# The late layers of a graph network on one core: passing and edge tiles take new places in the period, the products move ahead of the message passing, and the root is formed in the exponential's table set

## The chip, the cores and the metric

The kernel runs on one core of one Trainium2 chip. The metric is the device time of one execution in microseconds, given as the median of three runs. Engines are named as in the profile: PE is TensorE (PEld its weight loads), DVE is VectorE, ACT is ScalarE, POOL is GpSimd, SP is SyncE.

## What is computed

The input is x (8 batches, 1024 nodes, 64 channels) and a sparse symmetric graph of 1024 x 1024 zeros and ones. Four layers follow each other, each added to x and normalised over the channels:

```python
x = _layernorm(x + L0(x, adj, Wh, bh, W_out, b_out))      # 8 attention heads and an output attention
x = _layernorm(x + L1(x, adj, embedding, weight, bias))   # Chebyshev graph convolution, 3 orders
x = _layernorm(x + L2(x, adj, value, W1, b1, W2, b2, 0))  # 3 steps of message passing
x = _layernorm(x + L3(x, adj, W, a))                      # graph attention over the edges

def _layernorm(x, eps=1e-05):
    m, v = mean(x), var(x)                  # over the channels
    return (x - m) / sqrt(v + eps)
# L1: out = sum over orders k and embedding dims d of emb[n, d] * ((T_k(A) x) @ weight[d, k]) + bias
# L2, three times: v = relu([v, A v] @ W1 + b1) @ W2 + b2
# L3: softmax over m of leaky_relu(src[n] + dst[m]) where adj > 0.5, times h, then elu
```

## The kernel before

There are two programs in a row: `attention_stream` (L0) and `late_layers` (L1, L2, L3). The change touches only `late_layers`, which begins at about 1878 us.

Batches are taken in four pairs. Time is cut into periods of `SLOTS` = 22 slots, and the order of the instructions on each engine is written out by hand: every engine runs the loop `for slot in range(END)` and, in each slot, issues its share of what is due there, in the order of the lines. A slot has no length of its own. It is only an order, and each engine goes on as soon as its semaphores allow. In period p pair p is in the Chebyshev layer (`cheb_pair`), pair p-1 in message passing (`passing_pair`) and pair p-2 in the edge attention (`edge_pair`). So periods 0 to 5 hold: Chebyshev alone; Chebyshev and passing; all three, twice; passing and edges; edges alone.

*Chebyshev.* In slot 0 TensorE transposes x of the pair (`turn_x`, L817), in 1 and 2 it multiplies by the graph (`first_order`, L825), in 3 it turns the result back (`turn_first`, L834), in 4 and 5 it multiplies again (`second_order`, L842). From slot `PRODUCTS` = 6 on, one `products` a slot (L850, 12 matmul records on L863) fills one of two wide PSUM slots, and VectorE accumulates it into x with eight dependent steps (`accumulate`, L1085, L1095).

*Message passing.* From slot `PASSING` = 6 on there are four slots a step, for three steps: two halves of `effects` (L875, 16 records on L881), `hiddens` (L884), `news` (L898). ScalarE evicts effects and hidden values (L1240, L1245), VectorE writes the new v (`take_news`, L1104), and the next step's effects need both halves of it.

*Edge attention.* `turn_edge_x`, `edge_values`, `edge_scores` prepare a pair in slots 0 to 2 of its period. Then a tile a slot goes through a pipeline: `raise_tile` (ACT, L1283) three slots ahead, `maximum` (DVE, L1119) two ahead, `exponent` (ACT, L1292) one ahead, then `turn_tile` (PE, L938, 8 transposes into two thin banks), whose halves are copied by DVE (L1131) and ACT (L1280; in the last period both by DVE). Every second tile a `mixing` (L946) and a slot later a `back` (L958) follow. Sixteen tiles make a pair, the first at slot `TILES_FROM` = 5.

*Banks.* All thin PSUM results rotate over four banks in the order of TensorE's program (`thin_bank`, L755): each new result waits until the reader of the result four places before it has let go.

*Norms.* A norm is spread over three slots by `norm_from`: `centre` (DVE, L1022: a sum and a subtraction), then `square` (ACT) and `variance` (DVE, L1032), then `root` (ACT, L1202, Sqrt) and `scale` (DVE, L1040: a reciprocal and a product). Kind 1 closes the Chebyshev layer of a pair (from slot 21), kind 2 its message passing (from slot 17), kind 3 a single batch's edge layer (ten slots after the first tile's slot for the even batch, eight more for the odd one).

Within a slot TensorE's order is: edge preparation, `turn_tile`, message passing, Chebyshev orders, `mixing` and `back`, and `products` last. VectorE's is: tile copy, `take_news`, Chebyshev evictions, `maximum`, `take_back`, `scale`, `variance`, `accumulate`, `finish`, `centre`.

Of the kernel before, what the change touches and what calls it, by code (L numbers as in the profile page):

```python
# [26 lines left out]
B = 8  # L27
# [4 lines left out]
NT = N // P  # L32
# [5 lines left out]
STEPS = 3  # L38
# [560 lines left out]
def late_layers(nc, k, x_cur, out, embedding, weight, bias, value, W1, b1, W2, b2, W, a):  # L599

    SLOTS = 22
    PRODUCTS, PASSING, TILES_FROM = 6, 6, 5
# [18 lines left out]

    def edge_step(slot):
        e, j = divmod(slot - 2 * SLOTS - TILES_FROM + 3, SLOTS)
        return (e, j - 3) if 0 <= e < PAIRS else (None, 0)
# [3 lines left out]
    norm_from.update({SLOTS * (p + 1) + PASSING + 4 * STEPS - 1: (2, p) for p in range(PAIRS)})  # L628
    norm_from.update({SLOTS * (U // 2 + 2) + TILES_FROM + 10 + U % 2 * NT: (3, U) for U in range(B)})
# [6 lines left out]
    with ExitStack() as local:  # L636
# [3 lines left out]
        def sem(name):  # L640
            return local.enter_context(nc.semaphore(f"la_{name}"))
# [39 lines left out]
        summed, centred, squared, varied, rooted, inverted = (sem(name) for name in (  # L681
            "summed", "centred", "squared", "varied", "rooted", "inverted"))
# [71 lines left out]
        def _(pe):  # L754
# [151 lines left out]
            def turn_edge_x(e):  # L906
                pe.wait_ge(normed[2], e + 1)
                for half in range(2):
                    bank, full = thin_bank("x4", e, half)
                    for t in range(TPH):  # L910
                        last = pe.transpose(bank[:, at(0, t, P)], x_tile(e, half * TPH + t), k["ident"][:, :])
                    last.then_inc(full, 1)
# [54 lines left out]
            for slot in range(END):  # L967
                period, s = divmod(slot, SLOTS)
                c, m, prepared = cheb_pair(period), passing_pair(period), edge_pair(period)
                (e, j), part = edge_step(slot), s - PASSING  # L970
                if period == 0 and s == 1:
                    turn_embedding()
                if period == 0 and s == 3:
                    node_bias()
                    passing_weights()
                if period == 0 and s == 7:
                    later_weights()
                    turn_edge_weights()
                if period == 0 and s == 9:
                    score_weights()  # L980
                if prepared is not None and s == 0:
                    turn_edge_x(prepared)
                if prepared is not None and s == 1:
                    edge_values(prepared)
                if prepared is not None and s == 2:
                    edge_scores(prepared)
                if e is not None and 0 <= j < TILES:
                    turn_tile(TILES * e + j)
                if m is not None and 0 <= part < 4 * STEPS:
                    r = part // 4  # L990
                    if part == 0:
                        states(m)
                    if part % 4 < 2:
                        effects(m, r, part % 4)
                    elif part % 4 == 2:
                        hiddens(m, r)
                    else:
                        news(m, r)
                if c is not None and s == 0:
                    turn_x(c)  # L1000
                if c is not None and s in (1, 2):
                    first_order(c, s - 1)
                if c is not None and s == 3:
                    turn_first(c)
                if c is not None and s in (4, 5):
                    second_order(c, s - 4)
                if e is not None and 2 <= j <= TILES and j % 2 == 0:
                    mixing(QUARTERS * e + j // 2 - 1)
                if e is not None and 3 <= j <= TILES + 1 and j % 2 == 1:
                    back(QUARTERS * e + j // 2 - 1)  # L1010
                if c is not None and s >= PRODUCTS:
                    products(c, s - PRODUCTS)

        @block.vector
        def _(dve):
# [24 lines left out]
            def scale(kind, n):  # L1040
                i = norm_at[kind, n]
                X, (_, _, root), _ = norm_places(kind, n, i)
                dve.wait_ge(rooted, i + 1)
                dve.reciprocal(root, root).then_inc(inverted, 1)
                dve.wait_ge(inverted, i + 1)
                dve.tensor_tensor(X, X, rows_of(root), ALU.mult).then_inc(normed[kind], 1)  # L1046
# [111 lines left out]
            for slot in range(END):  # L1158
                period, s = divmod(slot, SLOTS)
                c, m, prepared = cheb_pair(period), passing_pair(period), edge_pair(period)  # L1160
                (e, j), part = edge_step(slot), s - PASSING
# [11 lines left out]
                if m is not None and 0 <= part < 4 * STEPS and part % 4 == 3:  # L1173
                    take_news(m, part // 4)
# [6 lines left out]
                if e is not None and 3 <= j <= TILES + 1 and j % 2 == 1:  # L1181
                    take_back(QUARTERS * e + j // 2 - 1)
# [4 lines left out]
                if c is not None and s >= PRODUCTS:  # L1187
                    accumulate(c, s - PRODUCTS)
# [6 lines left out]
        def _(act):  # L1195
# [6 lines left out]
            def root(kind, n):  # L1202
                i = norm_at[kind, n]
                _, (_, variance, place), _ = norm_places(kind, n, i)
                act.wait_ge(varied, 2 * i + 2)
                act.activation(place, variance, ACT.Sqrt).then_inc(rooted, 1)
# [102 lines left out]

            for n in range(TPH):  # L1310
                take_graph(n)
# [4 lines left out]
            for slot in range(END):  # L1316
                period, s = divmod(slot, SLOTS)
                c, m, prepared = cheb_pair(period), passing_pair(period), edge_pair(period)
                (e, j), part = edge_step(slot), s - PASSING
# [6 lines left out]
                if e is not None and e < PAIRS - 1 and 0 <= j < TILES:  # L1326
                    take_tile(TILES * e + j)
                if slot - 1 in norm_from:
                    square(*norm_from[slot - 1])
                if slot - 2 in norm_from:  # L1330
                    root(*norm_from[slot - 2])
                if prepared is not None and s == 0:
                    take_edge_x(prepared)
                if prepared is not None and s == 1:
                    take_edge_values(prepared)
                if prepared is not None and s == 2:
                    take_edge_scores(prepared)
                if m is not None and 0 <= part < 4 * STEPS:
                    r = part // 4
                    if part == 0:  # L1340
                        take_states(m)
                    if part % 4 < 2:
                        take_effects(m, r, part % 4)
                    elif part % 4 == 2:
                        take_hiddens(m, r)
                if c is not None and s == 0:
                    take_x(c)
                if c is not None and s in (1, 2):
                    take_first(c, s - 1)
# [8 lines left out]
        def _(pool):  # L1358
# [35 lines left out]
            for slot in range(END):  # L1394
                period, s = divmod(slot, SLOTS)
                c, m, part = cheb_pair(period), passing_pair(period), s - PASSING
# [4 lines left out]
                if m is not None and 0 <= part < 4 * (STEPS - 1) and part % 4 == 2:  # L1401
                    keep(m, part // 4)
# [39 lines left out]
```

## Time and profile before

| | us |
|---|---|
| median of 3 runs | 2717.05 (2715.38 to 2717.62) |
| the profiled execution | 2715.27 |
| its span, first to last instruction | 2713.5 |
| TensorE busy in the span | 2582.7 (95%) |
| VectorE busy | 2099.2 (77%) |
| ScalarE busy | 1731.6 (64%) |
| GpSimd busy | 1411.3 (52%) |

The shares of the whole span are led by the attention stream, which the change does not touch. The late layers have to be read by themselves, period by period. The rows further down do that. In them a start is in us from the start of the span, "x16" is a number of instructions, a bracket or a part behind the last bar is the idle time of the engine just before, with what ended it, and PEclk is the mean granted TensorE clock as a share of the full one.

### The profile page before, as it was taken

What the parts mean: (1) busy time and instruction counts of PE and PEld (TensorE: products, weight loads), DVE (VectorE), ACT (ScalarE), POOL (GpSimd) and SP (SyncE); (2) the same over time, 40 slices, a digit from 0 to 9 for tenths busy, and PEclk for the clock granted to TensorE, in tenths of its full rate; (3) what the DMA queues carried; (4) which work ended last, traced back from release to release, by engine and by line L of the source; (5) the groups of instructions that cost most, each with busy time, mean ns of one, the idle gap of its engine ahead of it and who ended that gap; (6) DMA issues with size and microseconds to landing.
All of it is one profiled execution on the core that took longest, in us unless ns stands there. A gap on an engine that the chain in (4) does not pass through costs nothing. (4 is left out here: it accounts for less than half of the span.)

```text
span 2713.5 us, 37626 instructions
## 1 busy us (share of the span) xinstructions
PE 2582.7 (95%) x13467; PEld 1328.9 (49%) x13467; DVE 2099.2 (77%) x3220; ACT 1731.6 (64%) x3103; POOL 1411.3 (52%) x382
## 2 busy tenths in 40 slices
PE   7999999999999999999999999998999898997876
PEld 4554555455455545545555455555443444444544
DVE  7898898898888988988989889885744356357347
ACT  5777777777777777777777777775011343443666
POOL 6776777677777767767767777664410000000000
PEclk9999999999999999999999999999999999999898
DMA  4000000000000000000000000001000000000000
GB/s 110 13 9 13 9 9 13 9 9 13 9 9 13 9 13 9 9 13 13 9 13 12 9 13 10 12 5 28 1 0 1 0 1 5 4 1 4 5 8 9
DMA packets 106638, 30.49 MB, mean 11 GB/s; under 512 B 96151, under 2 KB 97239, under 8 KB 106455
## 3 DMA queue, kind: packets, MB, share of 16 engines
q1 hardware_dynamic: 106454, 28.08, 5.0%
q8 instruction: 112, 1.84, 0.4%
q14 instruction: 72, 0.58, 0.1%
HBM read 25.70 MB, written 2.36 MB: 10 GB/s over the span
## 5 line engine op out<-in xcount | busy, mean ns | idle before, releaser
L591 POOL TENSOR_SCALAR st_floor_l<-st_tiles 128x1024 bf16<-128x1024 f32 x288 | 1305.6, 4533 | 523.1 <-DVE st_tiles L409 523.1
L504 ACT ACTIVATE st_weights_t<-st_turn 128x512 f32<-128x512 f32 x1152 | 625.0, 599 | 423.6 <-PE st_turn L318 423.5
L409 DVE TENSOR_TENSOR st_tiles<-st_S,graph 128x1024 f32<-128x1024 f32 x576 | 703.4, 1221 | 165.0 <-PE st_S L309 163.0
L497 ACT ACTIVATE st_tiles<-st_tiles,st_neg_max 128x1024 f32<-128x1024 f32 x576 | 666.2, 1157 | 10.7 <-DVE st_neg_max L422 10.4
L318 PEld LDWEIGHTS st_turn<-ident,st_tiles 128*128 128x128 f32 x4608 | 492.9, 141 | 257.9 <-issue 129.6
L318 PE MATMUL st_turn<-ident,st_tiles 128*128 128x128 f32 x4608 | 579.2, 278 | 5.7 <-ACT st_tiles L497 4.6
L309 PE MATMUL st_S<-st_x_t,st_q 64*128 64x512 f32 x2048 | 510.1, 615 | 1.9 <-ACT st_q L510 1.2
L332 PE MATMUL st_mix<-st_weights_t,x_cur 128*64 128x512 f32 x2048 | 495.9, 605 | 0.0
L422 DVE CUSTOM_DVE_ANT_0 st_tiles<-st_tiles,st_floor_e 128x1024 f32<-128x1024 f32 x288 | 352.6, 1224 | 7.6
L422 DVE CUSTOM_DVE_ANT_0 st_tiles<-st_tiles,st_floor_l 128x1024 f32<-128x1024 f32 x288 | 351.1, 1219 | 0.0
L1095 DVE SCALAR_TENSOR_TENSOR x_cur<-la_wide,la_emb,x_cur 128x128 f32<-128x128 f32 x512 | 178.9, 351 | 172.4 <-PE la_wide L863 156.3
L332 PEld LDWEIGHTS st_mix<-st_weights_t,x_cur 128*64 128x64 f32 x2048 | 124.2, 136 | 329.8 <-issue 315.9
L309 PEld LDWEIGHTS st_S<-st_x_t,st_q 64*128 64x128 f32 x2048 | 176.1, 186 | 168.3 <-issue 148.1
L414 DVE TENSOR_SCALAR st_floor_e<-st_tiles 128x1024 bf16<-128x1024 f32 x288 | 199.8, 694 | 9.6
L863 PE MATMUL la_wide<-la_w,la_order 64*128 64x512 f32 x768 | 188.3, 625 | 9.3 <-DVE x_cur L1095 8.5
L881 PE MATMUL la_thin<-la_graph_t,la_v 128*128 128x512 f32 x384 | 169.6, 594 | 1.9 <-DVE graph L1131 1.7
L1387 POOL COPY la_odd<-la_hidden 64x512 f32<-64x512 f32 x16 | 13.2, 826 | 278.5 <-ACT la_hidden L1252 278.0
L1371 POOL COPY la_v<-x_cur 128x1024 f32<-128x1024 f32 x4 | 4.1, 1036 | 283.9 <-DVE x_cur L1046 283.9
L863 PEld LDWEIGHTS la_wide<-la_w,la_order 64*128 64x128 f32 x768 | 71.4, 192 | 102.9 <-issue 80.2
L497 ACT ACTIVATION_READ_ACCUMULATOR st_tiles<-st_tiles,st_neg_max 128x1 f32 x576 | 119.9, 208 | 0.0
L943 PE MATMUL la_thin<-ident,graph 128*128 128x128 f32 x512 | 76.4, 294 | 39.8 <-ACT graph L1295 34.2
L881 PEld LDWEIGHTS la_thin<-la_graph_t,la_v 128*128 128x128 f32 x384 | 71.0, 190 | 86.9 <-issue 84.8
(167 smaller groups left out, 2169.5 us busy)
## 6 DMA issues: line engine op xcount, KB each, us to landing
st_scale<-st_scratch SPq DMA_DIRECT2D x128, 128.0 KB, 3.2
graph<-in_adj SPq DMA_DIRECT2D x8, 512.0 KB, 8.4
x_cur<-in_x SPq DMA_DIRECT2D x8, 256.0 KB, 4.7
out<-x_cur SPq DMA_DIRECT2D x8, 256.0 KB, 2.6
la_w<-in_L_gnn_weight SPq DMA_DIRECT2D x6, 256.0 KB, 4.4
st_scratch<-st_row_inv SPq DMA_DIRECT2D x64, 4.0 KB
st_head_w<-in_L_gnn_Wh SPq DMA_DIRECT2D x2, 256.0 KB, 3.8
st_out_w<-in_L_gnn_W_out SPq DMA_DIRECT2D x1, 256.0 KB, 11.2
```

The source lines that it names most:

```text
L309: last = pe.matmul(S[:, slot, at(0, half, HALF)], q[rows, u % 2, at(0, i, P)], xs[rows, :], start=True, stop=True)
L318: last = pe.transpose(bank[:, at(0, j, P)], tiles[:, t % RING, at(0, g * TPH + j, P)], k["ident"][:, :])
L332: last = pe.matmul(mix[half * C:(half + 1) * C, :], value, weights_t[:, u % 2, m, at(0, half, HALF)], start=m == 0, stop=m == NT - 1)
L409: dve.tensor_tensor(tiles[:, t % RING, :], S[:, slot, :], k["graph"][:, i, :], ALU.mult).then_inc(taken[slot], 1)
L414: dve.tensor_scalar(floor_e[:, p % 2, :], tiles[:, early(p) % RING, :], 0.0, NEG_HEADS, ALU.is_equal, ALU.mult).then_inc(floor_e_in, 1)
L422: dve.tensor_tensor_reduce(tiles[:, t % RING, :], tiles[:, t % RING, :], floor[:, p % 2, :], -1.0, BIG, ALU.add, ALU.min, neg_max[:, u % 4 ...
L497: act.activation(tiles[:, t % RING, :], tiles[:, t % RING, :], ACT.Exp, bias=neg_max[:, u % 4, i:i + 1], scale=-1.0, accum_out=row_sum[:, ...
L504: act.activation(weights_t[:, u % 2, g * TPH:(g + 1) * TPH, at(0, i, P)], bank.rearrange("p (t n) -> p t n", t=TPH), ACT.Copy).then_inc(fr ...
L591: pool.tensor_scalar(floor_l[:, p % 2, :], tiles[:, late(p) % RING, :], 0.0, NEG_HEADS, ALU.is_equal, ALU.mult).then_inc(floor_l_in, 1)
L863: last = pe.matmul(bank[:, q, :], orders[order][rows, at(0, t, P)], w[rows, order, at(0, d_half, HALF)], start=order == 0, stop=order == O ...
L881: last = pe.matmul(bank, v[:, m, 0:P], graph_t[:, m, at(0, half, HALF)], start=m == 0, stop=m == NT - 1)
L1095: last = dve.scalar_tensor_tensor(out=acc, in0=banks[:, :, at(0, j, C)], scalar=emb[:, t, d:d + 1], in1=acc, op0=ALU.mult, op1=ALU.add)
```

## The change

Places: passing takes five slots a step, the second of them without passing work (effects, nothing, effects, hidden, news); tiles start at slot 7 of a period, edge preparation at slot 2; the norm that closes passing starts at slot 20, the norm of an even batch at the ninth slot after the first tile's. Order in a slot on TensorE: tile transposes, edge preparation, products, passing, the rest. On VectorE the accumulation goes behind the tile copy, and `take_back` behind scale and variance. On ScalarE the norm's square and root go behind the evictions of edge preparation, passing and Chebyshev orders. Root: Sqrt and a reciprocal become Ln and Exp(-0.5 ...), both on ScalarE, and a table set that holds Ln and Exp is loaded once at the start of the late layers.

```diff
-    PRODUCTS, PASSING, TILES_FROM = 6, 6, 5
+    PRODUCTS, PASSING, TILES_FROM, PREPARE = 6, 6, 7, 2
...
+    def passing_part(s):
+        r, i = divmod(s - PASSING, 5)
+        return (r, ("effects", None, "effects", "hidden", "news")[i], i // 2) if 0 <= r < STEPS else (None, None, None)
...
-    norm_from.update({SLOTS * (p + 1) + PASSING + 4 * STEPS - 1: (2, p) for p in range(PAIRS)})
-    norm_from.update({SLOTS * (U // 2 + 2) + TILES_FROM + 10 + U % 2 * NT: (3, U) for U in range(B)})
+    norm_from.update({SLOTS * (p + 1) + PASSING + 5 * STEPS - 1: (2, p) for p in range(PAIRS)})
+    norm_from.update({SLOTS * (U // 2 + 2) + TILES_FROM + (18 if U % 2 else 9): (3, U) for U in range(B)})
...
         @block.tensor
-                if prepared is not None and s == 0:
-                    turn_edge_x(prepared)
-                if prepared is not None and s == 1:
-                    edge_values(prepared)
-                if prepared is not None and s == 2:
-                    edge_scores(prepared)
                 if e is not None and 0 <= j < TILES:
                     turn_tile(TILES * e + j)
-                if m is not None and 0 <= part < 4 * STEPS:
...
+                if prepared is not None and s == PREPARE:
+                    turn_edge_x(prepared)
+                if prepared is not None and s == PREPARE + 1:
+                    edge_values(prepared)
+                if prepared is not None and s == PREPARE + 2:
+                    edge_scores(prepared)
+                if c is not None and s >= PRODUCTS:
+                    products(c, s - PRODUCTS)
+                if m is not None and s == PASSING:
+                    states(m)
+                if m is not None and part == "effects":
+                    effects(m, r, half)
+                if m is not None and part == "hidden":
+                    hiddens(m, r)
+                if m is not None and part == "news":
+                    news(m, r)
...
-                if c is not None and s >= PRODUCTS:
-                    products(c, s - PRODUCTS)
...
         @block.vector
                 dve.wait_ge(rooted, i + 1)
-                dve.reciprocal(root, root).then_inc(inverted, 1)
-                dve.wait_ge(inverted, i + 1)
                 dve.tensor_tensor(X, X, rows_of(root), ALU.mult).then_inc(normed[kind], 1)
...
-                if m is not None and 0 <= part < 4 * STEPS and part % 4 == 3:
-                    take_news(m, part // 4)
+                if c is not None and s >= PRODUCTS:
+                    accumulate(c, s - PRODUCTS)
+                if m is not None and part == "news":
+                    take_news(m, r)
...
-                if e is not None and 3 <= j <= TILES + 1 and j % 2 == 1:
-                    take_back(QUARTERS * e + j // 2 - 1)
                 if slot - 2 in norm_from:
                     scale(*norm_from[slot - 2])
                 if slot - 1 in norm_from:
                     variance(*norm_from[slot - 1])
-                if c is not None and s >= PRODUCTS:
-                    accumulate(c, s - PRODUCTS)
+                if e is not None and 3 <= j <= TILES + 1 and j % 2 == 1:
+                    take_back(QUARTERS * e + j // 2 - 1)
...
         @block.scalar
                 act.wait_ge(varied, 2 * i + 2)
-                act.activation(place, variance, ACT.Sqrt).then_inc(rooted, 1)
+                act.activation(place, variance, ACT.Ln).then_inc(logged, 1)
+                act.wait_ge(logged, i + 1)
+                act.activation(place, place, ACT.Exp, scale=-0.5).then_inc(rooted, 1)
...
+            act.preload_act_table_set("natural_log_exp_and_others")
             for n in range(TPH):
                 take_graph(n)
...
-                if slot - 1 in norm_from:
-                    square(*norm_from[slot - 1])
-                if slot - 2 in norm_from:
-                    root(*norm_from[slot - 2])
...
                 if c is not None and s in (1, 2):
                     take_first(c, s - 1)
+                if slot - 1 in norm_from:
+                    square(*norm_from[slot - 1])
+                if slot - 2 in norm_from:
+                    root(*norm_from[slot - 2])
```

On GpSimd only the slots of `keep` follow those of the hidden values.

## Rows read from the trace of the kernel before

**Rows 1.** Busy time by stretch, P1 to P5: length, then busy (instructions) of each engine, PEclk

```profile
1974.65:2112.01 137.36, 131.30 (x458) 58.30 (x457) 62.76 (x153) 18.19 (x30) 11.50 (x13) 0.99 0.00 1
2112.01:2306.26 194.25, 175.15 (x783) 91.67 (x781) 98.06 (x221) 77.13 (x117) 13.28 (x13) 0.96 0.01 2
2306.26:2500.05 193.79, 174.76 (x779) 91.49 (x777) 102.01 (x228) 81.43 (x123) 13.27 (x13) 0.96 0.01 3
2500.05:2627.04 126.99, 105.32 (x514) 64.64 (x512) 59.26 (x107) 77.40 (x118) 9.15 (x12) 0.88 0.02 5
2627.04:2713.50 86.46, 49.77 (x342) 36.07 (x340) 55.17 (x105) 56.79 (x82) 0.00 (x0) 0.81 0.04 10
```

**Rows 2.** TensorE's longest wait in P2: who waited for whom, us, times, longest

```profile
PE la_thin L962 <- DVE graph L1131: 5.6, 3, 3.7
```

**Rows 3.** TensorE's waits on ScalarE's exponent, in P4 and then in P5

```profile
PE la_thin L943 <- ACT graph L1295: 11.2, 3, 8.3
...
PE la_thin L943 <- ACT graph L1295: 23.0, 9, 11.4
```

**Rows 4.** The chain of waits in the late layers: start, length, what

```profile
2029.77 1.98 PE la_thin L903 x16
...
2169.44 1.02 PE la_thin L943 x8
...
2206.22 2.78 PE la_wide L863 x12
2210.02 6.87 PE la_thin L881 x16
2216.89 1.88 PE la_thin L954 x16
...
2531.33 6.87 PE la_thin L881 x16
```

**Rows 5.** Timeline of the seam between P1 and P2

```profile
2091.06 1.42 DVE L1116 TENSOR_TENSOR x_cur<-la_thin,x_cur 128x512 f32<-128x512 f32 x2
...
2092.79 3.05 DVE L1095 SCALAR_TENSOR_TENSOR x_cur<-la_wide,la_emb,x_cur 128x128 f32<-128x128 f32 x8 [0.31 <-PE la_wide L863]
...
2095.76 1.21 DVE L1027 TENSOR_REDUCE la_total<-x_cur 128x16 f32<-128x1024 f32 x1
...
2099.35 1.22 DVE L1036 TENSOR_REDUCE la_var<-la_tmp 128x16 f32<-128x1024 f32 x1 [1.12 <-ACT la_tmp L1200]
...
2103.79 7.36 PE L863 MATMUL la_wide<-la_w,la_order 64*128 64x512 f32 x24 [5.05 <-DVE x_cur L1095]
...
2118.61 3.75 PE L919 MATMUL la_thin<-la_w,la_x_pairs 128*128 128x128 f32 x16 [5.57 <-ACT la_x_pairs L1258]
```

**Rows 6.** Groups by line from 1960 us on: shape, count | busy us, mean ns | idle before

```profile
L1123 DVE CUSTOM_DVE_ANT_0 graph<-graph,la_mask 128x1024 f32<-128x1024 f32 x64 | 80.3, 1255 | 8.8 <-ACT graph L1289 8.5
...
L1295 ACT ACTIVATE graph<-graph,la_neg_max 128x1024 f32<-128x1024 f32 x64 | 73.0, 1140 | 22.0 <-DVE la_neg_max L1123 21.8
...
L1131 DVE COPY graph<-la_thin 128x512 f32<-128x512 f32 x80 | 53.8, 687 | 35.3 <-PE la_thin L943 34.5
...
L1206 ACT ACT_TABLE_LOAD x11 | 14.1, 1283 | 0.2
...
L1206 ACT ACTIVATE la_std<-la_var 128x16 f32<-128x16 f32 (+1 forms) x16 | 3.4, 213 | 4.2 <-DVE la_var L1038 4.1
```

**Rows 7.** ScalarE's groups by line in P5: what was loaded, count | busy, mean | idle before

```profile
L1206 ACT ACT_TABLE_LOAD x3 | 3.8, 1283 | 0.1
L1302 ACT ACTIVATE la_mixed<-la_thin 128x256 f32<-128x256 f32 x9 | 3.5, 385 | 16.2 <-PE la_thin L954 16.2
L1295 ACT ACTIVATION_READ_ACCUMULATOR graph<-graph,la_neg_max 128x1 f32 x16 | 3.0, 188 | 0.0
L1295 ACT ACT_TABLE_LOAD x2 | 2.6, 1283 | 0.0
...
L1308 ACT ACT_TABLE_LOAD x1 | 1.3, 1283 | 0.0
```

## What the change does to the time

> **What bounds the kernel now.** I read the mean busy time per stretch first, cut at the places where a period of the late layers begins [rows 1]. The attention stream ahead of them is not touched, so only these stretches can move. I call them P1 to P5: P1 is the window that starts at 1974.65, P5 the one that starts at 2627.04. P0, ahead of them, holds Chebyshev work alone. In P1, P2 and P3 TensorE is busy 131.3 of 137.4, 175.2 of 194.3 and 174.8 of 193.8 us: it is the bound, with 6 to 19 us of idle time in each, and a granted clock of 0.96 in P2 and P3 says that some of the busy time ran at the lower of its two levels (1.2 instead of 2.4 GHz). In P4 it is busy 105.3 of 127.0, in P5 49.8 of 86.5.
>
> Next, who ended TensorE's waits. In P2 it is VectorE's copy of a turned tile [rows 2], and at the seam to P2 the accumulation (5.05 us) and ScalarE's eviction of the edge features (5.57 us) [rows 5]. In P4 and P5 it is the exponent on ScalarE [rows 3]: 11.2 and 23.0 us. The chain of waits confirms it: nearly all its pieces in P1 to P3 are products [rows 4]. So the kernel is bound by TensorE's work plus what it loses where two periods meet, and at the end by ScalarE.
>
> **Part 1, the new places, P1 to P3.** Nothing is removed from TensorE. A slot now has tile transposes, products, then message passing; a round of passing takes five slots (effects, none, effects, hidden, news) instead of four; tiles start two slots later. At the lines' durations [rows 4] a slot's TensorE work is 1.0 (tile) + 2.8 (products) + 1.9 (mixing) or 0.5 (back, by count a quarter of a mixing) + 6.9, 0, 6.9, 1.9 (hiddens, put at the length of the news) or 2.0 us. VectorE needs 0.69 (tile copy) + 3.05 (accumulation of eight steps) + 1.3 (maximum) + 0.5 (back, two operations smaller than a copy) = 5.5, ScalarE 1.33 (exponent, 1.14 and 0.19 to read out its sum) + 0.7 (a copy of VectorE's shape) + 1.14 (raise, of the exponent's shape and put at its length) + up to 1.4 (two evictions) = 4.6 at most [rows 5 to 7]. Only the empty slot (4.3 to 5.7) is near VectorE's 5.5, and 12 us slots stand on both sides of it. As long as the waits reach back a whole slot, the middle of a period runs at TensorE's pace. They do: the exponent issued in slot j is of tile j+1, the maximum of j+2, the raise of j+3. What is queued behind the accumulation now is the update of v and the maximum; the next effects wait for the update. With t the end of the products of a news slot, VectorE ends the update at t+3.1+1.4 = 4.5; TensorE does news (1.98), back or mixing (0.5, 1.9), a tile (1.0) and products (2.78) first and arrives at 6.2 or more. Hidden.
>
> What isn't hidden is the four thin banks in rotation. After a news slot, the second half of the next tile reuses the bank of the first news half, free at t+3.1+0.7+0.1 = 3.9; with a back ahead of it TensorE is there at 2.9. That is 1.0 us twice a period, nothing where a mixing stands there. Where an even image finishes (tile slot 9), four operations of a copy's shape (finish and centre, 2.8 us) behind ScalarE's two push VectorE's tile copy to 6.9 us after the slot, against 6.05: 0.9 us.
>
> The seam, in the same way, t being the end of products 14. VectorE: accumulation 3.2, update 4.6, maximum 5.9, back 6.35, centring of the second-to-last norm (1.21 and as much again) 8.85, tile copy 9.45, accumulation 12.5, variance (1.22 and a short scaling) 13.95, the other norm's centring 16.45, tile copy 17.1. TensorE: news, back, tile, products, mixing, tile, transposes of x to 11.0. Then, between two tiled periods, the back of slot 0 takes the bank of the tile of its own slot, which VectorE frees at 17.2: 6.2 us of waiting. At the seam P1 to P2, without tiles, only the edge transposes wait for the scaled norm (17.1, one first-order half of 6.9 us ahead of them): 4.5 us. After the 5.05 us wait of before, two products took 7.36 us, not 5.56 [rows 5, 4]: 1.9 us for the lower clock. I add 2.0 to each long wait.
>
> TensorE's work in P2 lies between its busy time 175.2 and that less the whole clock deficit, 0.04 x 194 = 7.8, so 167.4. I take 170 for P2 and for P3, since part of the deficit fell on idle time. P1: 131.3 less its deficit of 1.4 and 1.0 for the eight edge transposes that its window holds (as a tile's) = 128.9, no long wait, so **-8.5**. P2: 170 - 2.4 (last mixing and one back go to the next period) + 4.5 + 2.0 + 2.0 + 0.9 + 0.5 (first-order waits as now) = 177.5, **-16.8**. P3: 170 + 6.2 + 2.0 + 2.9 + 0.5 = 181.6, **-12.2**.
>
> **Part 2, P4.** Passing now starts a slot ahead of the tiles. Before, the first effects stood behind a tile whose exponent TensorE waited 8.3 us for [rows 3], and began 31 us after the edge transposes (2531 against 2500) [rows 4, 1]; now they follow the edge scores, some 9.5 us after them: -21.5. Against that: the last mixing of the pair before comes into P4 and waits for its tile's copy (17.2 against 10.6), 6.6 us, and with its own work and a back 9.5; three empty slots at ScalarE's pace of 3.4 us (1.33 + 0.7 + 1.14 and half a mixing's eviction), 10; the lower clock after two waits, 3; and a shorter end, where passing covers two tiles more, -5.5. Sum **-4.5**, between -12 and +4.
>
> **Part 3, one table set.** Eleven loads of 1283 ns stand before the root [rows 6], and each has its counterpart where Exp returns, as P5 shows (three against two and one) [rows 7]; all go, against one at the start. In P2 to P4 most lie beside products. In P5 ScalarE is the bound: 1.14 + 0.19 + 1.14 + 0.38 = 2.85 us a tile, and six loads lie there [rows 7]. Five are on its path: 6.4 us, the last is behind a variance all but 0.4 us. The root becomes two ScalarE instructions, 0.21 each (a logarithm shows in no row; the nearest is the root itself [rows 6]), and VectorE loses a reciprocal of about the same length: zero, within 0.3 a norm either way. The middle finish, one slot earlier and behind no load, gives 2.5 more. **-8.9**, between -6.4 and -11. The load at the start pushes the first graph evictions by 0.4 us in P0: **+0.4**, from 0 to 1.3.
>
> By the Trainium skill, ScalarE: Activation LUTs, section What ACT_TABLE_LOAD costs, each switch costs a drain of some 1380 ns beside the load's 1283. The rows do not agree: ScalarE sat idle 0.2 us in all before eleven loads [rows 6]. With that drain on five loads the sum would fall by another 6.9 us; it stands below as a rival.
>
> **The sum.** -8.5 - 16.8 - 12.2 - 4.5 - 8.9 + 0.4 = -50.5. The profiled execution took 2715.27 us (span 2713.5), so 2664.8 for it; the median of the runs is 1.8 us above, so I forecast **2667**. Its own bounds: if the seams hide and P4 gives 12, 2650; if the work of P2 and P3 is 175 and P4 loses 4, 2685.
>
> **The rivals.** *Late accumulations.* In the short slots VectorE may stay one accumulation (3.05 us) behind, and the rotating banks hand it to TensorE. About four such slots in each of P2 and P3: 8 x 3.05 = 24, so 2691. For it: today's waits end on that very copy [rows 2]. Against: 12 us slots in between, in which VectorE catches up.
>
> *Slower: the tile chain turns serial.* Products 2.78, accumulation 3.05, maximum 1.3, exponent 1.33 and transposes 1.0 are 9.4 us in one slot; if a tile's maximum and exponent fell into the slot of its transposes, each of about 11 short slots (mean 6.2) in P2 and in P3 would cost 3.2 more: +70, so 2737. It decides as soon as the maximum is not one whole slot ahead; by the order of the queues it is.
>
> *The set does not serve all.* If Prelu or Square were not in the new set, each tile would cost two loads, 2.57 us. No row shows that set; today both run beside either set without a load of their own. 16 x 2.57 = 41 in P5 and up to 15 in P4: 2708 to 2723.
>
> *The drain exists.* 6.9 less: 2660.
>
> **How the numbers follow.** Forecast 0.68, late accumulations 0.22, drain 0.04, serial chain 0.03, set 0.03. The range 2650 to 2692 takes in the forecast's bounds, the drain and the middle of the late accumulations. A measurement here tells 0.2% (5.4 us) from no change. Faster: 0.68 + 0.22 + 0.04 = 0.94; same 0.02, slower 0.04 from the last two.
>
> **What would show it.** Right: P2 near 178, P3 near 182; one TensorE wait of some 6 us at the back of slot 0 ended by the tile copy and one of some 4.5 us ahead of the first edge transposes; a single table load in the late layers; P5 under 80. Wrong in part 1: many waits of 1 to 3 us on the tile copy in the middle of P2. Wrong in part 2: first effects of P4 still 30 us after the edge transposes. Wrong in part 3: more than one load, or 1.4 us of idle time that vanishes with each.

## The result and the profile after

| | before | after |
|---|---|---|
| median, us | 2716.70 | 2673.63 (2671.66 to 2675.90) |
| ratio | | 0.9842, 95% interval 0.9825 to 0.9859 |
| span of the profiled execution | 2713.5 | 2669.9 |

The change made the kernel 43 us faster. The forecast was 2667, in a range of 2650 to 2692. These are the same stretches as in [rows 1], each cut where the first transposes of its period begin (the transposes of x up to P3, the edge transposes for P4 and P5), so a line has the length, each engine's busy time and the granted clock. The first line is P0, which [rows 1] leave out.

```profile
1890.47:1982.06 91.59, 82.00 (x308) 35.91 (x308) 59.64 (x148) 8.90 (x19) 32.11 (x9) 0.94 0.01 1
1982.06:2110.68 128.62, 128.37 (x451) 56.83 (x449) 56.65 (x145) 17.23 (x29) 11.50 (x13) 1.00 0.00 1
2110.68:2285.36 174.68, 167.99 (x763) 86.98 (x762) 98.67 (x219) 72.22 (x115) 13.41 (x13) 0.99 0.01 2
2285.36:2475.39 190.03, 175.73 (x806) 91.18 (x804) 109.98 (x242) 76.55 (x126) 13.40 (x13) 0.97 0.01 3
2475.39:2590.67 115.28, 103.37 (x514) 61.84 (x512) 51.36 (x92) 69.48 (x115) 9.16 (x12) 0.91 0.02 5
2590.67:2669.90 79.23, 49.93 (x342) 37.23 (x340) 54.46 (x102) 49.53 (x79) 0.00 (x0) 0.82 0.05 11
```

Five stretches are shorter and one is longer:

| | before | after | measured | forecast |
|---|---|---|---|---|
| ahead of P0 | 1889.40 | 1890.47 | +1.1 | 0 |
| P0 | 85.25 | 91.59 | +6.3 | +0.4 |
| P1 | 137.36 | 128.62 | -8.7 | -8.5 |
| P2 | 194.25 | 174.68 | -19.6 | -16.8 |
| P3 and P4 | 320.78 | 305.31 | -15.5 | -16.7 |
| P5 | 86.46 | 79.23 | -7.2 | -8.9 |
| sum | | | -43.6 | -50.5 |

P3 and P4 stand together because the forecast cut them behind the last tile and this table at the edge transposes. Of the 1.1 us ahead of P0, 0.8 is a later start of the late layers (1878.8 us instead of 1877.9); the load at the start, which the forecast put into P0, stands ahead of P0 by this cut and is in the other 0.2. In the profiles of the experiments below P0 begins anywhere from 1889.7 to 1892.3, so up to 2.6 us between two single times can come from ahead of P0, where the experiments change nothing but the table load. P1 is the clearest line. TensorE is busy 128.4 of 128.6 us at the full clock, so nothing but its own work is left there.

What TensorE still waits for in P3 and just behind it (who waited for whom, us, times, longest) takes the place of [rows 2], whose longest single wait was 3.7 us; the longest single wait of P2 before was the 5.57 us of [rows 5]:

```profile
PE la_thin L958 <- DVE graph L1131: 5.9, 1, 5.9
PE la_thin L966 <- DVE graph L1131: 5.5, 1, 5.5
PE la_thin L947 <- DVE x_cur L1116: 1.1, 1, 1.1
PE la_thin L947 <- DVE la_v L1110: 1.1, 1, 1.1
PE la_thin L947 <- DVE graph L1131: 0.7, 1, 0.7
```

Two long waits are left, one at either end of P3, and three short ones in the middle. L947 is the tile transposes, L966 the back, L958 the mixing. At the seam P1 to P2 the edge transposes (L915) wait for the scaled norm:

```profile
PE la_thin L915 <- DVE x_cur L1046: 3.9, 1, 3.9
```

The timeline of the seam P2 to P3 shows where the long wait there comes from:

```profile
2284.43 3.05 DVE L1095 SCALAR_TENSOR_TENSOR x_cur<-la_wide,la_emb,x_cur 128x128 f32<-128x128 f32 x8
...
2287.39 1.21 DVE L1038 TENSOR_REDUCE la_var<-la_tmp 128x16 f32<-128x1024 f32 x1
2288.64 0.17 DVE L1040 TENSOR_SCALAR la_var<-la_var 128x16 f32<-128x16 f32 x1
2288.72 1.21 DVE L1029 TENSOR_REDUCE la_total<-x_cur 128x16 f32<-128x1024 f32 x1
2289.97 1.22 DVE L1031 SCALAR_TENSOR_TENSOR x_cur<-la_total,x_cur 128x1024 f32<-128x1024 f32 x1
2291.11 0.68 DVE L1131 COPY graph<-la_thin 128x512 f32<-128x512 f32 x1
...
2291.94 1.08 PE L966 MATMUL la_thin<-dups,la_mixed 128*128 128x64 f32 x4 [5.55 <-DVE graph L1131]
```

VectorE does an accumulation, a variance and a centring in a row, and only then copies the last tile (2291.11). The back of that slot needs the bank which this copy frees.

The table loads of [rows 6, 7] are one:

```profile
L1208 ACT ACTIVATE la_std<-la_std 128x16 f32<-128x16 f32 (+1 forms) x20 | 4.3, 213 | 0.6
L1206 ACT ACTIVATE la_std<-la_var 128x16 f32<-128x16 f32 (+1 forms) x20 | 4.1, 207 | 16.6 <-DVE la_var L1040 16.5
L1312 ACT ACT_TABLE_LOAD x1 | 1.3, 1283 | 1.7 <-PEq L182 1.7
```

Twenty norms now take a logarithm (L1206, 207 ns) and an exponential (L1208, 213 ns) each, in place of a root of 213 ns and a reciprocal.

### The profile page after: what moved, and what is told of

Read it like the earlier page. It is cut to its first block and busy times, and to the rows that moved or that the text cites. A ratio compares the mean times of both kernels' runs of the same rounds, so it can differ in the third digit from the quotient of the medians.

```text
span 2669.9 us, 37603 instructions
## 1 busy us (share of the span) xinstructions
PE 2573.9 (96%) x13467; PEld 1321.5 (49%) x13467; DVE 2092.7 (78%) x3200; ACT 1705.4 (64%) x3101; POOL 1411.2 (53%) x382
## 5 line engine op out<-in xcount | busy, mean ns | idle before, releaser
L867 PE MATMUL la_wide<-la_w,la_order 64*128 64x512 f32 x768 | 181.0, 605 | 3.6 <-DVE x_cur L1095 3.0
L885 PE MATMUL la_thin<-la_graph_t,la_v 128*128 128x512 f32 x384 | 174.6, 609 | 0.0
L1244 ACT ACTIVATE la_even<-la_thin 64x512 f32<-64x512 f32 x24 | 14.2, 591 | 165.0 <-PE la_thin L885 165.0
L885 PEld LDWEIGHTS la_thin<-la_graph_t,la_v 128*128 128x128 f32 x384 | 72.8, 195 | 94.4 <-issue 92.9
L1297 ACT ACTIVATE graph<-graph,la_neg_max 128x1024 f32<-128x1024 f32 x64 | 73.0, 1141 | 65.8 <-DVE la_neg_max L1123 65.5
```

Source lines behind the costliest of these rows:

```text
L867: last = pe.matmul(bank[:, q, :], orders[order][rows, at(0, t, P)], w[rows, order, at(0, d_half, HALF)], start=order == 0, stop=order == O ...
L885: last = pe.matmul(bank, v[:, m, 0:P], graph_t[:, m, at(0, half, HALF)], start=m == 0, stop=m == NT - 1)
```

## Experiments

The columns of the table are the lengths of the stretches, cut as above, from one profiled execution each. The first four experiments ran on one chip, the next three on a second and the last two on a third; the kernel before ran beside each group, at medians of 2715.5 to 2717.5.

| kernel | P0 | P1 | P2 | P3 | P4 | P5 | median |
|---|---|---|---|---|---|---|---|
| before | 85.3 | 137.4 | 194.3 | 193.8 | 127.0 | 86.5 | 2716.70 |
| after | 91.6 | 128.6 | 174.7 | 190.0 | 115.3 | 79.2 | 2673.63 |
| norm first in P0 | 85.6 | 128.6 | 175.8 | 190.6 | 115.8 | 79.3 | 2668.32 |
| set alone | 87.0 | 137.6 | 194.7 | 193.9 | 123.3 | 79.7 | 2707.53 |
| places alone | 91.4 | 128.6 | 174.9 | 190.1 | 118.7 | 82.7 | 2678.29 |
| products last | 91.3 | 128.3 | 181.5 | 197.3 | 115.0 | 79.2 | 2685.43 |
| norm 1 later | 91.4 | 130.3 | 170.0 | 184.7 | 113.2 | 79.1 | 2661.37 |
| last tile on ScalarE | 91.3 | 128.6 | 176.2 | 180.7 | 111.5 | 76.8 | 2657.02 |
| all three | 87.1 | 130.3 | 170.0 | 177.7 | 120.5 | 76.5 | 2655.45 |
| the best | 85.6 | 130.3 | 170.0 | 181.0 | 111.5 | 76.8 | 2647.03 |
| P0 and last tile | 86.6 | 128.6 | 174.9 | 180.7 | 113.4 | 76.8 | 2654.14 |

### Why P0 grew: the norm first in period 0

The forecast did not have the growth of P0. This kernel undoes one part of the change, and only while the period is 0:

```diff
+                if period == 0 and slot - 1 in norm_from:
+                    square(*norm_from[slot - 1])
+                if period == 0 and slot - 2 in norm_from:
+                    root(*norm_from[slot - 2])
                 if e is not None and 0 <= j + 1 < TILES:
                     exponent(TILES * e + j + 1)
...
-                if slot - 1 in norm_from:
+                if period and slot - 1 in norm_from:
                     square(*norm_from[slot - 1])
-                if slot - 2 in norm_from:
+                if period and slot - 2 in norm_from:
                     root(*norm_from[slot - 2])
```

> The changed kernel, but in period 0 ScalarE issues the norm's square and root ahead of its evictions, as the kernel before did. Theory: P0 grew from 85.3 to 91.6 us because the squares and roots of the first norms now stand behind the evictions of the two first-order halves; VectorE, which waits for them, then copies the first-order result 6 us late and TensorE waits 5.96 instead of 0.79 us. So P0 near 85.3 again and 2667 (2673.6 - 6.3). Rival: the growth of P0 is the longer root (two ScalarE instructions instead of one): no change, 2673.

2668.32, ratio 0.9822 (0.9807 to 0.9836), and P0 at 85.6 us. The theory holds; the median fell by 5.3 us, since P2 to P4 came out 0.5 to 1.2 us longer each. In the kernel after, a square (L1200) of the second pair's norm stands behind an eviction (L1232) that has to wait for half a first-order product, and VectorE behind the square:

```profile
1899.58 0.60 ACT L1232 ACTIVATE la_order<-la_thin 128x512 f32<-128x512 f32 x1 [6.01 <-PE la_thin L835]
1900.07 1.05 ACT L1200 ACTIVATE la_tmp<-x_cur 128x1024 f32<-128x1024 f32 x1
1901.15 1.22 DVE L1038 TENSOR_REDUCE la_var<-la_tmp 128x16 f32<-128x1024 f32 x1 [11.57 <-ACT la_tmp L1200]
...
1914.92 1.28 DVE L1077 COPY la_first_nat<-la_thin 128x512 f32<-128x512 f32 x2
...
1915.74 2.05 PE L851 MATMUL la_thin<-la_graph_t,la_first_nat 128*128 128x512 f32 x2 [5.96 <-DVE la_first_nat L1077]
```

With the norm first, the same square comes 6.6 us earlier and the copy (L1077) is five us earlier:

```profile
1893.46 1.04 ACT L1200 ACTIVATE la_tmp<-x_cur 128x1024 f32<-128x1024 f32 x1
1894.54 1.22 DVE L1038 TENSOR_REDUCE la_var<-la_tmp 128x16 f32<-128x1024 f32 x1 [4.96 <-ACT la_tmp L1200]
...
1909.75 1.28 DVE L1077 COPY la_first_nat<-la_thin 128x512 f32<-128x512 f32 x2
...
1910.58 2.05 PE L851 MATMUL la_thin<-la_graph_t,la_first_nat 128*128 128x512 f32 x2 [0.79 <-DVE la_first_nat L1077]
```

The wait is 0.79 again instead of 5.96. The rest is clock: TensorE is busy 81.0 us in P0 here and 82.0 in the kernel after, at 0.98 against 0.94:

```profile
1890.47:1976.07 85.60, 81.03 (x308) 35.58 (x307) 59.54 (x148) 8.78 (x19) 32.24 (x9) 0.98 0.01 1
```

### The two halves of the change: the set alone, the places alone

The set alone is the kernel before with these lines:

```diff
-                act.activation(place, variance, ACT.Sqrt).then_inc(rooted, 1)
+                act.activation(place, variance, ACT.Ln).then_inc(logged, 1)
+                act.wait_ge(logged, i + 1)
+                act.activation(place, place, ACT.Exp, scale=-0.5).then_inc(rooted, 1)
...
-                dve.reciprocal(root, root).then_inc(inverted, 1)
-                dve.wait_ge(inverted, i + 1)
...
+            act.preload_act_table_set("natural_log_exp_and_others")
```

> The kernel before with the one table set alone (logarithm and exponential for the root, no reciprocal, one load at the start), every place and order as before. Theory: five loads of 1.28 us on the path of P5 go, 6.4 us, and P2 to P4 gain 0 to 2 us each: 2705 to 2711. Rival (each load also costs a drain that no row shows, 1.38 us): 7 us more, 2697 to 2704. Rival (the loads are hidden): 2717.

2707.53, ratio 0.9963 (0.9949 to 0.9978): 9 to 10 us, inside the theory's figures. P5 is 6.7 us shorter (five loads are 6.4), P4 3.7, P2 and P3 nothing. The rival with a drain asked for 7 us more, and P5 gives no more than about the loads themselves; that rival falls. P0 is 1.7 us longer, with nearly the same waits as before and TensorE busy 82.6 instead of 81.0 us at a clock of 0.96 instead of 0.98. So the longer root alone is not the 6.3 us of P0; the next kernel, with the old root and the new order, has 91.4.

The places alone are the kernel after with those lines undone.

> The changed kernel with the square root and the reciprocal as before (all table loads are back), all new places and orders kept. Theory: the two halves of the change add up, so P5 is 6.4 to 9 us longer and the rest as in the changed kernel: 2680 to 2683. Rival (with the new places the loads lie beside other work): 2674 to 2676. Rival (the gain of the places needs the free ScalarE): over 2690.

2678.29, ratio 0.9857 (0.9843 to 0.9872). P5 is 82.7 us here: the loads are worth 3.4 us with the new places and 6.7 with the old ones. So the truth lies between the theory and the first rival. With the new places part of the loads lies beside other work, and the two halves overlap: -10 for the set alone and -39 for the places alone make more than the -43 of both.

### The order in a slot: the products last

```diff
         @block.tensor
-                if c is not None and s >= PRODUCTS:
-                    products(c, s - PRODUCTS)
                 if m is not None and s == PASSING:
                     states(m)
...
                     back(QUARTERS * e + j // 2 - 1)
+                if c is not None and s >= PRODUCTS:
+                    products(c, s - PRODUCTS)
...
         @block.vector
-                if c is not None and s >= PRODUCTS:
-                    accumulate(c, s - PRODUCTS)
                 if m is not None and part == "news":
                     take_news(m, r)
...
                     take_back(QUARTERS * e + j // 2 - 1)
+                if c is not None and s >= PRODUCTS:
+                    accumulate(c, s - PRODUCTS)
```

> The changed kernel with the products at the end of a slot on TensorE and the accumulation behind the tile's other work on VectorE, as before; places, set and norm order kept. Theory: the places carry the gain of P2 and P3 and the order gives a part: tile copies stand behind an accumulation again (waits of 1.2 and 3.7 us as in the kernel before), the bank waits after the news (1.07, twice a period) go; P2 and P3 2 to 6 us longer each, P1, P4 and P5 unchanged: 2678 to 2686. Rival (the order is worth nothing): 2674. Rival (the order is what lets the middle run at TensorE's pace): P2 and P3 back near 190, over 2695.

2685.43, ratio 0.9879 (0.9862 to 0.9895). P2 and P3 are 6.8 and 7.3 us longer, P1, P4 and P5 as they were. So the order is worth about 12 us of the 43 by the medians, near the upper end of what was expected, and 14 by P2 and P3 in the two profiles. One of the four times was 2677.03, at a mean granted clock of 0.986 instead of 0.983; see the last section on that. TensorE's waits in P2 of this kernel:

```profile
PE la_thin L915 <- DVE x_cur L1046: 6.0, 1, 6.0
PE la_thin L958 <- DVE graph L1131: 3.3, 3, 1.2
PE la_thin L966 <- DVE graph L1131: 3.0, 3, 1.0
```

Six waits of about 1 us a period, on mixing and back, end on the tile copy; P3 has six as well. The seams wait longer too, 6.0, 6.6 and 6.7 us in place of 3.85, 5.55 and 5.91. This is the rival of the late accumulations, at a third of the price that the prediction gave it, and only where the products stand last. With the products first it does not occur.

### The seams: the norm of kind 1 a slot later, and the last tile on ScalarE

The first kernel starts the norm that closes the Chebyshev layer one slot later:

```diff
-    norm_from.update({SLOTS * p + SLOTS - 1: (1, p) for p in range(PAIRS)})
+    norm_from.update({SLOTS * p + SLOTS: (1, p) for p in range(PAIRS)})
```

> The changed kernel with the norm that closes the Chebyshev layer (kind 1) started one slot later, so that at a seam VectorE does its centring (2.45 us) behind the last tile's copy and behind the scaling of the passing norm. Theory: the waits at the seams are VectorE's queue. P1 to P2: 3.85 us ahead of the edge transposes falls to about 1 and the lower clock behind it goes, 4 to 5 us; P2 to P3: 5.55 becomes 3.1; P3 to P4: 5.91 becomes 3.5. Together 9 to 10: 2664. Rival: the second norm is needed in time for the next states, and its delay shows there: no gain or a loss, 2674 or more.

2661.37, ratio 0.9798 (0.9784 to 0.9813): 12 us off the kernel after, a little more than expected. The waits that were 3.85, 5.55 and 5.91 us:

```profile
PE la_thin L958 <- DVE graph L1131: 3.5, 1, 3.5
PE la_thin L966 <- DVE graph L1131: 3.2, 1, 3.2
PE la_thin L966 <- ACT la_mixed L1304: 2.3, 1, 2.3
...
PE la_thin L915 <- DVE x_cur L1046: 0.5, 1, 0.5
```

They are VectorE's queue: each is shorter by about the 2.45 us of a centring (3.4 at the edge transposes). The 2.3 us on `la_mixed` (L1304) are new: at the seam P3 to P4 the back now waits for ScalarE's eviction of the mixing, which stands behind a square. P1 is 1.7 us longer, by one wait of 1.6 us for the copy of the first-order result; the states are not delayed. The second kernel lets ScalarE copy both halves of a pair's last tile:

```diff
         @block.vector
-                    take_tile(TILES * e + j, 0)
+                    if e == PAIRS - 1 or j < TILES - 1:
+                        take_tile(TILES * e + j, 0)
...
         @block.scalar
                 if e is not None and e < PAIRS - 1 and 0 <= j < TILES:
+                    if j == TILES - 1:
+                        take_tile(TILES * e + j, 0)
                     take_tile(TILES * e + j)
```

> The changed kernel, but ScalarE copies both halves of the last tile of a pair (the first three pairs), so its bank no longer waits for VectorE. Theory: the 5.55 us wait of P2 to P3 is the bank of that tile's first half; it goes, with 1.5 to 2 us of lower clock behind it: 7 us. At P3 to P4 the wait of the last mixing (5.91) goes too, but the edge transposes then wait for the scaled norm about as long: 0 to 2. So 2664 to 2667. Rival: the wait is not for the bank but for the norms: 2673.

2657.02, ratio 0.9786 (0.9770 to 0.9802). P3 is 9.4 us shorter, so the wait was for the bank and not for the norms. Of the 9.4, 5.5 is idle time of TensorE and 3.9 its busy time, at a clock of 1.00 instead of 0.97. P4 and P5 gain 3.8 and 2.5 as well, more than expected, though the edge transposes of P4 now wait 5.4 us for the scaled norm, as foreseen:

```profile
PE la_thin L915 <- DVE x_cur L1046: 5.4, 1, 5.4
```

P4 and P5 gain by the clock. For almost the same instructions TensorE is busy 99.9 us instead of 103.4 in P4, and 47.2 instead of 49.9 in P5, at clocks of 0.96 and 0.86 instead of 0.91 and 0.82. The line is P5:

```profile
2578.22:2655.00 76.78, 47.20 (x342) 35.03 (x340) 54.40 (x104) 49.43 (x79) 0.00 (x0) 0.86 0.05 11
```

Why the clock is higher in P5, whose own instructions the edit does not touch, is not shown.

### All three edits, and two versions that leave a norm in its place

> The three edits together: norm first in period 0, kind 1 a slot later, both halves of a pair's last tile on ScalarE. Theory: the gains are at different places and add up: 6.3 in P0, 4.5 at P1 to P2, 7 at P2 to P3, 7 at P3 to P4 (there only both edits together free the edge transposes), so 2649. Rival (they share one cause and overlap): 2658 to 2664.

2655.45, ratio 0.9769 (0.9754 to 0.9784), against 2649 expected. P2 gains 4.7 us (4.5 foreseen at that seam), but P0 gains 4.5 of 6.3, P1 loses 1.7, and P3 and P4 together took 298.1 us, not the 292.1 of the kernel with the last tile alone. Its four times were 2655.76, 2655.59, 2647.03 and 2655.32, with mean granted clocks of 0.987, 0.987, 0.991 and 0.987. The profiled one, the slowest, shows this stretch at the seam P3 to P4, and this wait in it:

```profile
2457.50:2474.60 17.10, 14.45 (x59) 11.50 (x58) 8.67 (x11) 7.16 (x13) 4.28 (x4) 0.50 0.00 0
```

```profile
PE la_thin L966 <- ACT la_mixed L1305: 2.6, 1, 2.6
```

For 17.1 us TensorE was at its lower level, and busy 14.45 of them; the rest is the wait of the back (L966). I took this for the price of two short waits (this one and one of 2.1 us just ahead of the stretch) in place of one long one, and let the last pair's norm stay where it was:

```diff
-    norm_from.update({SLOTS * p + SLOTS: (1, p) for p in range(PAIRS)})
+    norm_from.update({SLOTS * p + SLOTS - (p == PAIRS - 1): (1, p) for p in range(PAIRS)})
```

> As the three edits together, but the norm of kind 1 is a slot later only for the first three pairs; the last pair's stays where the changed kernel has it. Theory: in the kernel with all three edits P4 took 120.5 us, against 111.5 where only the last tile was moved, because TensorE's clock stayed at the lower level from 2457.5 to 2474.6 though TensorE was nearly always at work there, after two short waits (2.1 and 2.7 us) in place of one long one (5.4); one of its four times was 8.5 us under the others, at a mean clock of 0.991 instead of 0.987. With the long wait back P4 takes 111.5 and the whole 2643 to 2645. Rival: P4 is longer in the kernel of the three edits for another reason than the late norm of the last pair (the tile's two copies, or the earlier arrival): P4 stays at 120, 2652.

2647.03 (five times, 2646.68 to 2652.39), ratio 0.9754 (0.9741 to 0.9768): 27 us under the kernel after, the lowest median of all. P4 took 111.5 us, as the theory had it. But the edit is not shown to be worth the 8 us between the two medians. Up to the last pair's norm the two programs are the same, and in the two profiles 3.4 us of the 8.7 between them lie ahead of P1; and one time of the kernel with all three edits was 2647.03 too. The kernel without the later norm at all:

> Norm first in period 0 and both halves of a pair's last tile on ScalarE, the norm of kind 1 as in the changed kernel. Theory: the two gains add: 2657.0 - 5.5 = 2651.5, with P0 near 85.6 and P3 near 180.7. Rival (where a period falls in time matters more than these waits): off by more than 3 us either way.

2654.14, ratio 0.9772 (0.9758 to 0.9785), between theory and rival. It has the same wait of 5.4 us ahead of the edge transposes of P4 as the best one. The clock behind it differs in the two profiles, the first line of the best kernel, the second of this one:

```profile
2455.90:2462.70 6.80, 5.61 (x25) 5.22 (x26) 4.25 (x8) 2.27 (x6) 2.44 (x4) 0.50 0.00 0
```

```profile
2460.60:2477.70 17.10, 14.45 (x57) 11.51 (x58) 7.24 (x12) 6.28 (x14) 4.28 (x4) 0.50 0.00 0
```

6.8 us at the lower level in one, 17.1 in the other, after the same wait. So my reading of the run before falls: a long wait does not protect from the long stretch. Nor does that stretch alone explain the longer P3 and P4. These are P3 and P4 together in the kernel with all three edits, in the best and in this one:

```profile
2279.33:2577.45 298.12, 278.98 (x1318) 154.74 (x1317) 164.05 (x330) 147.03 (x244) 23.28 (x25) 0.95 0.02 4
2275.98:2568.45 292.47, 271.94 (x1319) 150.18 (x1317) 163.19 (x330) 146.80 (x244) 23.29 (x25) 0.98 0.02 4
2282.45:2576.55 294.10, 274.24 (x1318) 152.41 (x1317) 159.49 (x329) 146.98 (x244) 22.56 (x25) 0.97 0.02 4
```

The first is 5.6 us longer than the second, and TensorE's busy time, for the same work, is 7.0 us more at a lower mean clock. So the clock is what makes it longer. But the third kernel has a stretch of 17.1 us as well and is only 1.6 us longer than the best; the first has further lower stretches later in P4. What decides between 6.8 and 17.1 stays open. P4's own length is no measure of it either, since an earlier start of the edge transposes moves time from P3 to P4.

## Why the prediction was right, and where it was not

**The places, P1 to P3: right, in mechanism and in size.** P1 came out at 128.6 us (128.9 forecast), P2 at 174.7 (177.5). The middle runs at TensorE's pace. The bank wait behind the news is 1.07 us, twice a period (1.0 forecast), the one behind an even image's finish 0.7 (0.9). The seams wait 3.85, 5.55 and 5.91 us where 4.5, 6.2 and 6.6 were played out, each 0.65 to 0.7 less. At the seam P2 to P3 VectorE ends the last tile's copy 16.5 us after the end of products 14, not 17.1: in the timeline above three of the five operations behind the accumulation start 0.08 to 0.09 us before the one ahead of them ends, which the sum of durations does not know. The kernels of the seams show that these waits are what the working said, VectorE's queue of two norms: ahead of the last tile's copy at either end of P3, ahead of the scaled norm at the seam P1 to P2. P2 is 2.8 us better than forecast: TensorE is busy 168.0 us, lower clock included, where the forecast has 170 - 2.4 + 2.0 = 169.6, and waits 6.7 where it has 7.9. One reading was wrong and changed nothing: the prediction calls nearly all pieces of the chain in P1 to P3 products. In [rows 4] one line of six is products (L863); what all six show is that the pieces are TensorE's.

**P3 and P4: right within 1.2 us in the sum** (-15.5 against -16.7). The first effects of P4 begin 8.5 us after the edge transposes, against 31 before [rows 1, 4]:

```profile
2475.39 1.84 PE L915 MATMUL la_thin<-ident,x_cur 128*128 128x128 f32 x8
...
2483.93 7.03 PE L885 MATMUL la_thin<-la_graph_t,la_v 128*128 128x512 f32 x16
...
2495.16 1.97 PE L947 MATMUL la_thin<-ident,graph 128*128 128x128 f32 x8 [3.32 <-ACT graph L1297]
```

In this timeline of TensorE the effects (L885) fill the time in which ScalarE raises and exponentiates the first tile, and only the second tile (L947) is waited for, 3.3 us, where [rows 3] had 8.3. That term is shown, and so is the wait of the last mixing, 5.9 us (6.6 forecast). The other terms of P4 (10 for the empty slots, 3 for the clock, -5.5 for the end) were not measured one by one, so how well the sum fits says little about each of them.

**The table set: right in mechanism, but two gains in one sum overlap.** The five loads on P5's path were priced at 6.4 us; the set alone took 6.7 from P5. The further 2.5 us for the middle finish come from a new place. The places alone took 3.8 us from P5 with the loads still in it, and both halves together 7.2, not 10.5. ScalarE's waits for the centred image in P5, which an earlier finish was to shorten, did become shorter, the first line before, the second after:

```profile
ACT la_attended L1200 <- DVE x_cur L1029: 7.9, 3, 3.0
ACT la_attended L1200 <- DVE x_cur L1031: 4.9, 2, 3.0
```

But other waits grew: ScalarE's idle time in P5 is 29.7 us before (86.46 - 56.79) and 29.7 after (79.23 - 49.53), so its gain there is the 7.3 us of busy time. In the kernel with the last tile on ScalarE the same instructions of P5 take 76.8 us at a higher clock, so the 1.7 us that the forecast missed here are no more than what the clock moves in P5, for which the prediction has no term. By the Trainium skill, ScalarE: Activation LUTs, section What ACT_TABLE_LOAD costs, a drain of some 1380 ns belongs to each switch; here neither the idle time ahead of the loads (0.2 us for eleven of them [rows 6]) nor P5 without them (6.7 us shorter) shows it, and the measurement decides.

**P0: the step that failed.** The prediction gave P0 only the load at the start, +0.4. It said of the period that it "holds Chebyshev work alone", and it costed the move of square and root behind ScalarE's evictions at nothing, without naming what hides it. In P1, where TensorE is idle 0.3 us in all, the move is hidden; for the seams behind it no run tests it. In P0 three norms run in the first slots, and in the lines above VectorE's variance waits 11.57 us for a square that now stands behind the end of a first-order half. P0 grew by 6.3 us, and the first experiment gives 6.0 of it back. The sum missed by 6.9 us (-43.6 against -50.5), and P0 alone by 5.9. The other errors nearly cancel, which is luck: P2 and P1 are 3.0 us better than forecast, P3 and P4, P5 and the time ahead of P0 4.0 worse.

**The rivals.** Late accumulations did not occur, and the kernel with the products last shows that the order prevents them. The serial chain did not occur: the middle of P2 and of P3 has three short waits each, of 1.1 us at most. The set serves all functions: one load. The drain did not show.

## What to carry to other kernels

When instructions of one engine change places in a written order, go through every period in which that line is issued, the first and the last above all. A move that is hidden in the full periods may stand bare in the one that fills the pipeline, and it has to be costed there by the queue it is moved behind. A long wait at a seam can often be read from the queue of the engine that frees the resource: which work stands ahead of the release, and could another engine release it?

## What the runs showed of the hardware that was not expected

After one and the same wait of 5.4 us TensorE's granted clock stayed at its lower level for 6.8 us in two profiles (the last tile on ScalarE, the best) and for 17.1 in a third, though TensorE was at work nearly all that time: 5.6 of 6.8 in the best, and 14.45 of 17.1 in the third, where the other 2.5 us are still the wait. The kernel with all three edits had one time of four 8.3 to 8.7 us under the rest, at a mean clock of 0.991 instead of 0.987, and the kernel with the products last one 7 to 10 us under the rest, at 0.986 instead of 0.983. Only one execution of each was profiled, so which stretch of lower clock the faster ones lack is not shown. In the best kernel TensorE met no wait of over 1.7 us in P1, P2 and P3 until the one of 5.4 us that ends P3, and the clock stayed at the full level until that wait, 1.00 in each line:

```profile
1975.72:2106.02 130.30, 128.41 (x450) 56.84 (x448) 56.48 (x145) 17.12 (x29) 11.45 (x13) 1.00 0.00 1
2106.02:2275.97 169.95, 166.58 (x762) 85.85 (x761) 98.78 (x219) 72.35 (x116) 13.36 (x13) 1.00 0.01 2
2275.97:2456.95 180.98, 172.01 (x806) 89.45 (x804) 110.90 (x237) 77.00 (x127) 14.14 (x13) 1.00 0.02 4
```
